# Attention kernel: a shorter VectorE exponential with its constant term on TensorE, and a new split of units

### What is the reference?

```python
x = x + 0.5 * ffn(layernorm(x))
# attention: H = 16 heads, D = 8, 16 channels, B = 32, S = 256
Q, K, V = proj(Wq, bq), proj(Wk, bk), proj(Wv, bv)      # (B, H, S, D)
for w in range(16):
    m = cos(phase_modulators)[w]                         # one number per head
    scores = einsum('bhqd,bhkd->bhqk', Q * m, K * m) * SCALE
    scores = scores * cos(KERR * scores * scores)
    acc += einsum('bhqk,bhkd->bhqd', softmax(scores), V) * interference_weights[w]
x = x + (acc / 16) @ Wo + bo
x = x + 0.5 * ffn(layernorm(x))
```

### What was edited?

VectorE computes 5 of 64 units instead of 4. Its exponential has six passes (I, M, Q, W, E, e) instead of seven: the fractional power is a quartic whose constant term is left out of the tile, and for a cell with such a unit TensorE adds it, in 8 more matmuls of 256 columns, as the power of two (left in its own buffer) times a copy of V scaled by the constant, `v_const`. The two scratch buffers swap parts from one such unit to the next. ScalarE writes its four buffers in turn, one per unit, and waits for the cell that read the buffer four turns earlier. The two strided reductions that summed eight channels are replaced by three adds of halves (32, 16 and 8 rows of 17 or 16 elements), which run a cell later. The passes and the bursts stand in other cells. The weights of a group of heads are loaded from HBM for each body instead of from a copy in SBUF.

```diff
-OFFLOADED = {8: 0, 15: 7}
-PASSES = 7
-ACT_PAIR = 2 * PAIR_CELLS - len(OFFLOADED)
-SLOTS = 4 + (1 if OFFLOADED else 0)
+OFFLOADED = (6, 14, 18, 26, 30)
+PASSES_IN = (
+    (("I", 0), ("M", 0), ("Q", 0),), (("W", 0),), (), (("E", 0), ("e", 0),),
+    (("I", 1),), (), (), (("M", 1), ("Q", 1),),
+    (("W", 1), ("E", 1),), (), (), (("e", 1),),
+    (), (("I", 2),), (), (("M", 2), ("Q", 2), ("W", 2), ("E", 2), ("e", 2),),
+    (("I", 3),), (), (), (),
+    (("M", 3), ("Q", 3),), (("W", 3),), (("E", 3), ("e", 3),), (("I", 4),),
+    (), (), (), (("M", 4), ("Q", 4), ("W", 4), ("E", 4), ("e", 4),),
+    (), (), (), (),
+)
+PASS_COUNT = 6
+ACT_BODY = 2 * CELLS - len(OFFLOADED)
+VEC_SLOT = 4
 
 
 
 EXP_TOP = 64 * 2 ** 23
 MANTISSA, ONE_BITS, EXPONENT = 0x007FFFFF, 0x3F800000, 0x7F800000
-QA, QB, QC, QD = -2.20090898, 14.1460673, 2.04437128, 2.66380447
+QE, QW, QM, QQ = 37.6797618, 1.54356314, -1.70058876, 14.9355406
...
+TURNS = []
+for _c in range(CELLS):
+    TURNS += [_c] if _c in OFFLOADED else [_c, _c]
+    if _c == OFFLOADED[-1]:
+        TURNS += [None] * (len(OFFLOADED) % 4)
+assert len(TURNS) % 4 == 0
+
+
+def slots_of(c):
+
+    return [n % 4 for n, at in enumerate(TURNS) if at == c]
...
+AT = (("st1", (1, 1, 2, 3)), ("k", (4,)), ("q", (5,)), ("turn", (7,)), ("v", (8,)), ("wo", (9,)),
+      ("nat", (10, 11, 12, 12, 16, 17, 20, 20)), ("peak", (22,)), ("st0", (24, 24, 28, 28)))
...
-                    for h in range(PAIRS):
-
-                        if h == 0:
+                    for turn, c in enumerate(TURNS):
+                        if c is None:
+                            continue
+                        pair, within = c // PAIR_CELLS, c % PAIR_CELLS
+                        if turn == 0:
                             act.wait_ge(work_used, bursts_before(i))
-                        else:
+                        elif within == 0 and TURNS[turn - 1] != c:
                             act.wait_ge(work_used, bursts_before(i) + (place("st", (1, BPQ - 1), first, last) + 1))
-                        for c in range(PAIR_CELLS):
-                            m, jj = (i * PAIRS + h) * PAIR_CELLS + c, c % HPP
-                            if not (isinstance(i, int) and m < 2):
-                                act.wait_ge(cell_done, m - 1)
-                            for k in range(2):
-                                if c in OFFLOADED and k == 1:
-                                    continue
-                                w = 2 * (c // HPP) + k
-                                act.reg_load(scale, s.chan_scale[0:1, bass.ds(
-                                    (i % GROUPS) * (HPG * WL) + (h * HPP + jj) * WL + w, 1)].bitcast(I32))
-                                nc.scalar.activation(ex[:, 2 * jj + k].rearrange("p b k q -> p (b k q)"),
-                                                     st[:, h, jj].rearrange("p b q -> p (b q)"), ACT.Exp,
-                                                     scale=scale).then_inc(exp_done, 1)
+                        read = TURNS[turn - 4]
+                        if turn >= 4 and read is not None:
+                            act.wait_ge(cell_done, i * CELLS + (read + 1))
+                        elif turn < 4 and read is not None and not first:
+                            act.wait_ge(cell_done, (i - 1) * CELLS + (read + 1))
+                        mine = slots_of(c)
+                        k = sorted(mine).index(turn % 4)
+                        w = 2 * (within // HPP) + k
+                        act.reg_load(scale, s.chan_scale[0:1, bass.ds(
+                            (i % GROUPS) * (HPG * WL) + (pair * HPP + c % HPP) * WL + w, 1)].bitcast(I32))
+                        nc.scalar.activation(ex[:, turn % 4].rearrange("p b k q -> p (b k q)"),
+                                             st[:, pair, c % HPP].rearrange("p b q -> p (b q)"), ACT.Exp,
+                                             scale=scale).then_inc(exp_done, 1)
...
-                                                   ex[:, 2 * jj:odd + 1:odd - 2 * jj, b, kc, :],
+                                                   ex[:, slots[0]:slots[1] + 1:slots[1] - slots[0], b, kc, :],
                                                    start=(jj == 0 and kc == 0), stop=(jj == 1 and kc == 1))
+                    if c in OFFLOADED:
+                        power = (bits, frac)[order % 2][:].bitcast(F32).rearrange("p (b k q) -> p b k q", b=BPQ, k=2)
+                        for kc in range(2):
+                            for b in range(BPQ):
+                                ins = nc.tensor.matmul(psum[STRIP * b:STRIP * (b + 1), bank, SEQ:2 * SEQ],
+                                                       v_const[:, b, kc, h, :], power[:, b, kc, :],
+                                                       start=False, stop=False, skip_group_check=True)
...
-                def exp_pass(k, i, h, c):
-
-                    order = sorted(OFFLOADED).index(c)
-                    unit = (i * PAIRS + h) * len(OFFLOADED) + order
-                    n, jj = unit * (PASSES - 1), c % HPP
-                    e = ex[:, 4].rearrange("p b k q -> p (b k q)")
-                    power, f = bits[:].bitcast(F32), frac[:].bitcast(F32)
-                    if k == 0:
-                        if h == 0:
-                            dve.wait_ge(work_used, bursts_before(i))
-                        else:
-                            dve.wait_ge(work_used, bursts_before(i) + BPQ)
-                        if not (isinstance(i, int) and unit == 0):
+                def exp_pass(name, i, order):
+
+                    c = OFFLOADED[order]
+                    unit = i * len(OFFLOADED) + order
+                    n, h = unit * (PASS_COUNT - 1), c // PAIR_CELLS
+                    whole, part_of = (bits, frac) if order % 2 == 0 else (frac, bits)
+                    e = ex[:, VEC_SLOT].rearrange("p b k q -> p (b k q)")
+                    power, m = whole[:].bitcast(F32), part_of[:].bitcast(F32)
+                    fresh = isinstance(i, int) and unit == 0
+                    before = i * CELLS + (OFFLOADED[order - 1] + 1) if order else (i - 1) * CELLS + (OFFLOADED[-1] + 1)
+                    if name == "I":
+                        dve.wait_ge(work_used, bursts_before(i) + (BPQ if h else 0))
+                        if not fresh:
                             dve.wait_ge(vec_exp_done, unit)
-                        w = 2 * (c // HPP) + 1
-                        factor = s.chan_bits[:, bass.ds((i % GROUPS) * (HPG * WL) + (h * HPP + jj) * WL + w, 1)]
-                        nc.vector.tensor_scalar(bits[:], st[:, h, jj].rearrange("p b q -> p (b q)"), factor,
+                            if order == 0 and len(OFFLOADED) % 2 == 1:
+                                dve.wait_ge(cell_done, before)
+                        w = 2 * ((c % PAIR_CELLS) // HPP) + 1
+                        factor = s.chan_bits[:, bass.ds((i % GROUPS) * (HPG * WL) + (h * HPP + c % HPP) * WL + w, 1)]
+                        nc.vector.tensor_scalar(whole[:], st[:, h, c % HPP].rearrange("p b q -> p (b q)"), factor,
                                                 float(EXP_TOP), ALU.mult, ALU.add).then_inc(pass_done, 1)
-                    elif k == 1:
+                    elif name == "M":
                         dve.wait_ge(pass_done, n + 1)
-                        nc.vector.tensor_scalar(frac[:], bits[:], MANTISSA, ONE_BITS, ALU.bitwise_and,
+                        if not fresh:
+                            dve.wait_ge(cell_done, before)
+                        nc.vector.tensor_scalar(part_of[:], whole[:], MANTISSA, ONE_BITS, ALU.bitwise_and,
                                                 ALU.bitwise_or).then_inc(pass_done, 1)
-                    elif k == 2:
+                    elif name == "Q":
                         dve.wait_ge(pass_done, n + 2)
-                        nc.vector.tensor_scalar(bits[:], bits[:], EXPONENT, None, ALU.bitwise_and).then_inc(pass_done, 1)
-                    elif k == 3:
+                        nc.vector.scalar_tensor_tensor(out=e, in0=m, scalar=QM, in1=m, op0=ALU.add,
+                                                       op1=ALU.mult).then_inc(pass_done, 1)
+                    elif name == "W":
                         dve.wait_ge(pass_done, n + 3)
-                        if not (isinstance(i, int) and unit == 0):
-                            before = sorted(OFFLOADED)[order - 1]
-                            pair = i * PAIRS + h - (1 if order == 0 else 0)
-                            dve.wait_ge(cell_done, pair * PAIR_CELLS + (before + 1))
-                        nc.vector.scalar_tensor_tensor(out=e, in0=f, scalar=QA, in1=f, op0=ALU.add,
+                        nc.vector.scalar_tensor_tensor(out=m, in0=m, scalar=QW, in1=power, op0=ALU.add,
                                                        op1=ALU.mult).then_inc(pass_done, 1)
-                    elif k == 4:
+                    elif name == "E":
```

(134 more changed lines are left out.)

19 lines of the change are left out of this document (9 added, 10 removed).

### What does the profiler show before the change?

One profiled execution on the slowest core, in us unless ns is written; L12 is line 12 of the kernel. 1 busy time (PEld: TensorE's weight loads), 2 busy tenths in 40 slices (PEclk: granted clock), 3 DMA queues, 4 the chain that ended last, 5 costly groups with the idle time before them and its releaser, 6 DMA issues. The chain is left out here.

```text
span 4025.4 us, 64590 instructions
## 1 busy us (share of the span) xinstructions
PE 3123.8 (78%) x23502; PEld 1151.0 (29%) x23502; DVE 3524.2 (88%) x3572; ACT 3679.6 (91%) x2304; POOL 114.5 (3%) x147
## 2 busy tenths in 40 slices
PE   6777777787778777778777777778787777778668
PEld 3332222222222222222222222222222222222124
DVE  4768999999999999999899999998999999999846
ACT  5559999999999999999999999999999999999955
POOL 2400000000000000000000000000000000000012
PEclk9879999999999999999999999999999999999979
DMA  2000000000000000000000000000000000000001
GB/s 59 1 21 8 8 0 7 7 7 7 7 7 7 7 0 7 7 7 7 7 7 7 7 2 5 7 7 7 7 7 7 7 7 0 7 7 0 1 1 42
DMA packets 26267, 32.79 MB, mean 8 GB/s; under 512 B 1264, under 2 KB 21744, under 8 KB 26224
## 3 DMA queue, kind: packets, MB, share of 16 engines
q1 hardware_dynamic: 26224, 32.23, 2.3%
HBM read 5.91 MB, written 4.19 MB: 3 GB/s over the span
## 5 line engine op out<-in xcount | busy, mean ns | idle before, releaser
L801 ACT ACTIVATE ex<-st 128x2048 f32<-128x2048 f32 x1920 | 3476.9, 1897 | 159.8 <-PE att_psum L885 121.6
L885 PE MATMUL att_psum<-ex,v_now 128*32 128x512 f32 x16384 | 1997.1, 607 | 777.9 <-ACT ex L801 740.5
L885 PEld LDWEIGHTS att_psum<-ex,v_now 128*32 128x32 f32 x16384 | 438.7, 110 | 1968.2 <-issue 1224.2
L949 DVE COPY st<-att_psum 128x1024 f32<-128x1024 f32 x256 | 310.4, 1213 | 189.5 <-PE att_psum L852 189.5
L937 DVE TENSOR_REDUCE peak<-att_psum 128x4 f32<-128x1024 f32 x256 | 310.0, 1211 | 76.7 <-PE att_psum L837 76.6
L1014 DVE STREAM_TRANSPOSE turned<-att_psum 128x512 f32<-128x512 f32 x512 | 362.4, 708 | 11.6 <-PE att_psum L885 11.6
L992 DVE SCALAR_TENSOR_TENSOR ex<-frac 128x2048 f32<-128x2048 f32 x128 | 292.8, 2287 | 15.7 <-PE att_psum L885 7.2
L852 PE MATMUL att_psum<-qs,km 32*128 32x256 f32 x2048 | 295.9, 408 | 1.4 <-DVE qs L942 1.4
L837 PE MATMUL att_psum<-km,qs 32*128 32x256 f32 x2048 | 292.5, 404 | 4.6 <-DVE peak L937 4.1
L1000 DVE SCALAR_TENSOR_TENSOR bits<-frac,bits 128x2048 f32<-128x2048 f32 x128 | 292.4, 2284 | 2.2
L996 DVE SCALAR_TENSOR_TENSOR frac<-frac 128x2048 f32<-128x2048 f32 x128 | 292.4, 2284 | 1.1
(11 more groups left out here) (147 smaller groups left out, 1689.6 us busy)
## 6 DMA issues: line engine op xcount, KB each, us to landing
rows<-ft SPq DMA_DIRECT2D x32, 512.0 KB, 2.9
gp<-groups SPq DMA_DIRECT2D x32, 163.0 KB, 2.0
x<-in_x_dram SPq DMA_DIRECT2D x8, 512.0 KB, 7.5
out_dram<-x SPq DMA_DIRECT2D x4, 1024.0 KB, 5.1
groups<-in_groups_dram SPq DMA_DIRECT2D x1, 652.0 KB, 7.0
params<-in_params_dram SPq DMA_DIRECT2D x1, 632.0 KB, 6.8
early<-in_early_dram SPq DMA_DIRECT2D x1, 392.0 KB, 3.8
```

The costliest lines, as they stand in the source:

```text
L801: nc.scalar.activation(ex[:, 2 * jj + k].rearrange("p b k q -> p (b k q)"), st[:, h, jj].rearrange("p b q -> p (b q)"), ACT.Exp, scale=sca ...
L885: ins = nc.tensor.matmul(psum[STRIP * b:STRIP * (b + 1), PV + (c // HPP) % 4, :], v_now[:, b, kc, h * HPP + jj, :], ex[:, 2 * jj:odd + 1:o ...
L949: ins = nc.vector.tensor_copy(st[:, h, :, b, :], banks)
```

### What were the times without the change?

| what | value |
|---|---|
| time, median of 3 runs | 4026.46 us |
| profiled execution, its own time | 4027.22 us |
| its span | 4025.4 us |
| ScalarE (ACT) busy | 3679.6 us, 91% of the span |
| VectorE (DVE) busy | 3524.2 us, 88% |
| TensorE (PE) busy | 3123.8 us, 78% |
| TensorE weight loads (PEld) busy | 1151.0 us, 29%, beside the matmuls |
| idle time ahead of ScalarE's exponentials | 159.8 us, of it 121.6 us ended by the matmuls of L885 |

### Did it help?

Faster: a run takes 2.5% less time than it did.

The changed kernel takes 3922.98 us (median of 4 runs, 3903.93 to 3941.62) against 4025.64 us for the kernel before (median of 4 runs, one more than stands ahead of the prediction): a ratio of 0.9745, with a 95% interval of 0.9696 to 0.9793. It is faster by 103 us, and its own runs lie eight to nine times as far apart as those of the kernel before (37.7 against 4.4 us). The profiled execution is the longest of the four, 3941.62 us.

The account below looks back on a forecast made before the run. ScalarE's exponentials were taken to bound the attention bodies: one saved and half the gaps closed gives about 109 us a body, 3.9 us x 32 = 125 us less, so 3902 us, range 3850 to 3990.

Parts of the forecast that it names:

- ScalarE sets the pace, and one exponential less a body is worth 58 us: In the 32 attention bodies: 59 instead of 60 exponentials of about 1.81 us, saving 1.8 us a body, 58 us in all.
- one-unit lead: Behind VectorE-shared cells, ScalarE puts only one unit between a cell's end and its buffer's reuse; claimed cause of the gaps.
- Always at least two units: With ScalarE's four buffers in turn, at least two units, 3.6 us, precede a buffer's reuse; most of 4.4 us should close.
- Half of the gaps closed, the rest lost where VectorE's passes stand in lumps: Per attention body: the exponential saved and half of ScalarE's 4.4 us of gaps closed, giving about 109 us.
- the 4.4 us: ScalarE's short gaps in one attention body before the change, all ended by the matmuls that free its buffers.
- the lumps: VectorE's passes standing together in an attention body, up to 9.3 us, expected to keep the rest of the gaps open.
- A body took 112.94 us before: Base of the sum: distance between recurrences of the same point of the attention pattern, 1119.93 less 1006.99.
- VectorE's work falls from 103 to 102 us a body: In the attention: slightly cheaper units and adds for reductions, plus scaled V; VectorE then 95% of a 106.8 us body.
- 1.17: Adds replacing the eight reductions (8.2 us a body) were estimated at 4.7 us a body; this is the reflection's figure for one sum.
- TensorE gains a few microseconds of matmuls, harmless at 78% busy: In each attention body, 40 small matmuls more on the shared cells cost TensorE, busy 78%, a few microseconds.

### Why was the prediction right in its number and partly wrong in its reasons?

I forecast 3902 us with a range of 3850 to 3990; the kernel took 3922.98 us, 103 us less than before where I expected 124. The main cause of the gain is the order of ScalarE's buffers: put alone into the kernel before, the four buffers written in turn took it from 4026.65 to 3918.52 us. The fifth exponential moved to VectorE gained nothing on top of that, because TensorE's loop grew by 40 matmuls in each body (one of the 32 rounds of the attention) and its instructions were fetched anew in each pass: with the same columns in 20 matmuls, which leaves out half of the constant, the changed kernel took 3852.82 us.

- **ScalarE sets the pace, and one exponential less a body is worth 58 us.** Right in its size, but it didn't show in the changed kernel. In a body in which TensorE's clock stays full, ScalarE is busy for 106.45 us, against 108.71 before; the kernel with 20 wide matmuls is 66 us faster than the one with the buffers in turn alone (3852.82 against 3918.52).
- **The gaps come from the one-unit lead behind a cell that VectorE shares.** Right, and shown both ways: the buffers in turn alone took the idle time ended by TensorE's matmuls from 121.6 to 23.5 us; taken back from the changed kernel, they cost 83 us (4006.15 against 3922.98). "Always at least two units" was wrong in one place: five units don't divide by four, so one turn is skipped, the lead there is one unit, and there stands the one gap that is left in every body, 0.73 us.
- **"Half of the gaps closed, the rest lost where VectorE's passes stand in lumps", 109 us a body.** This step failed. In bodies at the full clock nearly all of the 4.4 us closed (0.9 are left), and the lumps, where several passes stand in one place, cost nothing measurable: nearly every body of the kernel with 20 wide matmuls takes 107.07 us with the same lumps and the same passes. What the 2.2 us allowed for them paid for was the fetching, which I hadn't seen.
- **A body took 112.94 us before.** This base of the sum was too high by 0.35 us. It was read from one body in which the clock fell to half for 3.4 us; in the trace of the kernel before, 20 of 31 bodies take 111.8 us, the others up to 114.5, and the mean is 112.6. Over 32 bodies that is 11 of the 21 us by which the time was missed.
- **VectorE's work falls from 103 to 102 us a body.** Mis-sized, without effect: busy 103.43 us in the changed body of 107.34, against 103.53 before. The adds that sum eight channels take 0.72, 0.45 and 0.29 us, 1.45 us together, where I had 1.17. At 96% busy VectorE still kept up.
- **TensorE gains a few microseconds of matmuls, harmless at 78% busy.** The work is small as said (five times 1.05 us) and harmless indeed: the kernel that does it in half as many matmuls is the fastest. What I didn't count is the instructions. With 40 more matmuls a body the instruction queue went from 26 to 288 packets, and with the first score burst put back at the head of the body TensorE stands still there for 2.14 us, at each of the loop's 29 jumps back. With the matmuls cut to 8 columns, so that their work is nearly gone and their number stays, the kernel still took 3912.81 us; without them 3867.55 us.
- **What the fetching becomes in the changed kernel.** Its direct stops are small: ahead of the first cell of a body TensorE waits 2.08 us, for ScalarE, where it waits 1.87 us in the kernel with 20 wide matmuls, and one stop of 0.15 us follows. But in 15 of 32 bodies of the profiled execution TensorE's clock is at 0.50 of full speed (1.2 of 2.4 GHz) for 10 to 14 us at the head of the body. Score bursts and cells stand in that stretch, and ScalarE loses 3.6 and 1.6 us for a buffer. The 15 bodies took 111.3 to 112.9 us, 78 us more than 15 of 107.07 us, of the 90.7 us between this execution's span and that of the kernel with 20 wide matmuls. The runs point the same way: the four took 3903.93, 3918.77, 3927.19 and 3941.62 us at a mean granted clock of 0.968, 0.962, 0.959 and 0.956.
- **What stays open.** That the fetching leads to the long stretches at the low clock rests on the comparison alone: stretches over 8 us occur in the bodies only of kernels with 288 packets. With the score burst put back at the head they are gone, though the packets stay, and the kernel still took 3913.75 us. Short stretches occur without fetching, and which body gets a long one stays open, since TensorE's idle times ahead of it are nearly the same in a body without one (1.30 and 2.08 us against 1.32 and 2.18).

The Trainium skill, page "Runtime: NRT & Kernel Launch", section "Instruction fetch mechanics", says that TensorE's instruction memory holds 128 KiB, is refilled in blocks of 16 KiB or 256 instructions, and that a taken branch whose target is outside the current window of two blocks forces a fetch before execution goes on. The trace agrees on the size of a block, 4.72 MB in 288 packets, and on a stall at the branch, 2.14 us. It doesn't agree on the window: a pass of the loop before left 1392 matmul and weight-load records, by an estimate from this page 5.4 blocks, and its jumps back fetched nothing. Nor does the size of the memory explain the limit. The changed loop left 1552 such records a pass, 6.1 blocks by the same estimate, less than the eight of 128 KiB, and still each jump back brought nine packets; with 1472 records, 5.8 blocks, it brought none. Some 80 further records of TensorE's sequencer in each pass add a third of a block to all three. The measurement decides, and what sets the limit between the two stays open. The same section calls the crossing of a block mostly hidden; in the kernel with matmuls of 8 columns a stop of 0.56 us within a burst was measured, which no run ties to one crossing.

So the number came out right by luck, because two errors offset each other: more of the gaps closed than I had allowed for, and a cost that I hadn't seen took the fifth unit's gain away.

### What carries over to other kernels?

Where a buffer ring has as many slots as before but is freed in pairs, count the lead in units at every irregular place; writing slots strictly in turn can be worth more than the work one moves. Before adding small instructions to a hardware loop that is already long, look at the instruction queue of the profile: if it moves data during the loop, the loop's instructions are being fetched anew, and fewer, wider instructions with the same work may buy the time back. A time inside the predicted range does not confirm its terms: here the fifth unit, the six passes and the tree of adds together gave nothing on top of the buffers' order until the matmuls were halved. And a base read from one round of a loop can be off; the mean over all rounds is safer.

### What was unexpected of the hardware?

Whether a loop is fetched anew shows in the instruction queue and hardly anywhere else: between 20 and 40 added matmuls a body the queue went from 27 to 288 packets (0.44 to 4.72 MB), nine for each jump back, although the first pass through the loop had brought about six. Where nothing else hides it, it shows as "issue" time on TensorE, 2.14 us at the loop's head. The half clock that some bodies of the changed kernel have behind it cost more, up to 5.9 us a body.

Work on TensorE that costs nothing can even help: with 20 wide matmuls more a body the clock never fell in the bodies and the kernel took 3852.82 us, without them it fell 15 times and the kernel took 3867.55 us. That the clock alone made these 15 us is not shown.
